# Edge features and one-hot rows in one tile of the message passes, six fetched columns in their last trip, and a bias added to x

## The edit

The last node tile has only 53 nodes. In the message passes its one-hot needs 64 rows, and 48 rows below it now hold the edge features of the fetched columns, as three bf16 parts of 16 rows; beside them stand 48 rows of edge weights in the split table. One product of 112 rows thus does what the last node tile's product and the separate edge feature product did. VectorE makes the 64 one-hot rows in each trip, three loads for each kind of group bring the 48 feature rows, and the last tile is no longer loaded from DRAM. The last trip of a message pass fetches 6 columns instead of 11, all in its last two groups, and GpSimd gathers the other 26 (21 before). The last but one trip stands out of TensorE's loop. The second buffer of source numbers moves into unused space of another array. The bias of GIN1's last layer is added to x by VectorE and no longer by a product of ones.

```diff
--- before.py
+++ after.py
@@ -181,11 +181,18 @@
 
     def fed(self, q):
 
-        return TILES[q][len(TILES[q]):] if self.k == 0 else TILES[q][len(TILES[q]) - KEPT if self.k == 1 else 1 if self.k < 5 else 0:]
+        n = len(TILES[q])
+        if self.k < 2:
+            return TILES[q][n - self.k * KEPT:]
+        return TILES[q][int(self.k < 5):n - self.mixes(q)]
+
+    def mixes(self, q):
+
+        return 2 <= self.k < 5 and q == len(TILES) - 1
 
     def by_scalar(self, q):
 
-        return TILES[q][len(TILES[q]) - KEPT:] if self.k == 0 else TILES[q][:len(TILES[q]) - len(self.fed(q))]
+        return TILES[q][len(TILES[q]) - KEPT:] if self.k == 0 else range(TILES[q].start, self.fed(q).start)
 
     def by_vector(self, q):
 
@@ -195,11 +202,12 @@
 TILES = [range(0, 7), range(7, 13), range(13, 19), range(19, NT)]
 UMAX = 12
 HOT, LESS, LAST = Hot((3, 3, 3, 3)), Hot((2, 3, 3, 3)), Hot((0, 0, 3, 3))
+MIXED = 64 + 3 * EF
 KEPT = 3
 KEEPING = 2
 SOURCED = 5
 STEP, TOP, PEAK = 4194304.0, 1024.0, 32.0
-PASSES = ([Pass(0, HOT, LAST), Pass(1, HOT, LAST)] + [Pass(2 + l, LESS, LESS) for l in range(NLAYER)]
+PASSES = ([Pass(0, HOT, LAST), Pass(1, HOT, LAST)] + [Pass(2 + l, LESS, LAST) for l in range(NLAYER)]
           + [Pass(5 + l, HOT, LAST, WG) for l in range(2)])
 BANKS_BEFORE = [sum((TRIPS - 1) * w.banks + w.last.banks for w in PASSES[:k]) for k in range(len(PASSES) + 1)]
 GATHERED = []
@@ -302,8 +310,9 @@
         ringQ = edge_side[:, 0:QRING * COLS * D].rearrange("p (s n) -> p s n", s=QRING)
         ringE = edge_side[:, QRING * COLS * D:][:, 0:ERING * cold_max * P // 2].bitcast(BF16).rearrange(
             "p (s n) -> p s n", s=ERING)
-        hot_features = nodes[:, 0:UMAX * P // 2].bitcast(BF16)
-        src_hot = [sb(f"src_hot{s}", [P, UMAX * P], I16) for s in range(2)]
+        mixed = nodes[:, 0:UMAX * P // 2].bitcast(BF16)
+        beyond = NT * 3 * D // 2
+        src_hot = [sb("src_hot", [P, UMAX * P], I16)[:], FM[7][:, beyond:beyond + UMAX * P // 2].bitcast(I16)]
         hot_stage = nodes[:, 0:TRIPS * UMAX].bitcast(I32)
         hot_stage_h = nodes[:, TRIPS * UMAX:TRIPS * UMAX * 3 // 2].bitcast(I16)
         zero_row = sb("zero_row", [P, WG])
@@ -359,8 +368,7 @@
         w12 = sb("w12", [P, 2, HID])
         w13 = sb("w13", [P, 2, D])
         c1 = sb("c1", [P, 4])
-        b13 = sb("b13", [1, 4, D])
-        ones_row = sb("ones_row", [1, P])
+        b13 = sb("b13", [P, D])
         centre = sb("centre", [D, D])
         off_mean = sb("off_mean", [P, 4])
         enc_w, enc_b = sb("enc_w", [D, P]), sb("enc_b", [P, 1])
@@ -394,7 +402,7 @@
 
             size = UMAX * P
             if way.k:
-                return [eighths(t * size, size) for t in range(NT)]
+                return [mixed if way.mixes(len(TILES) - 1) and t == NT - 1 else eighths(t * size, size) for t in range(NT)]
             small = [t for q in range(len(TILES)) for t in way.by_scalar(q)]
             large = [t for q in range(len(TILES)) for t in way.by_vector(q)]
             return [eighths(small.index(t) * size, size) if t in small else
@@ -456,7 +464,7 @@
         slot_open = [sem(f"slot_open{s}") for s in range(RING)]
         q_in = [sem(f"q_in{s}") for s in range(QRING)]
         ef_in = [sem(f"ef_in{s}") for s in range(ERING)]
-        hot_ef_in = sem("hot_ef_in")
+        hot_ef_in, mixed_ready = sem("hot_ef_in"), sem("mixed_ready")
         edge_product, edge_added = sem("edge_product"), sem("edge_added")
         edge_summed, clipped = sem("edge_summed"), sem("clipped")
         summed = sem("summed")
@@ -556,8 +564,7 @@
                 (g_a[:, l, 0:1], a[f"L3_gnn_a_src{l + 1}"].unsqueeze(1)),
                 (g_a[:, l, 1:2], a[f"L3_gnn_a_dst{l + 1}"].unsqueeze(1)),
                 (g_a[:, l, 2:3], a[f"L3_gnn_a_src{l + 1}"].unsqueeze(1))]
-        for j in range(4):
-            weight_loads.append((b13[:, j, :], a["L1_gnn_b3"].unsqueeze(0)))
+        weight_loads.append((b13[:], a["L1_gnn_b3"].partition_broadcast(P)))
 
         def store(eng, c):
 
@@ -590,7 +597,9 @@
                     if m - 2 < TRIPS:
                         sp.wait_ge(hot_ready, len(TILES) * (m - 1))
                     sp.wait_ge(lent_ready, len(TILES) * (m - 1))
-                sp.dma_start(src_hot[m % 2][:], hot_src[i:i + 1].rearrange("o e -> (o e)").partition_broadcast(P)
+                    if 2 * TRIPS <= m - 2:
+                        sp.wait_ge(mixed_ready, m - 1 - 2 * TRIPS)
+                sp.dma_start(src_hot[m % 2], hot_src[i:i + 1].rearrange("o e -> (o e)").partition_broadcast(P)
                              ).then_inc(src_hot_in[m % 2], 16)
 
             def load_edges(l, g):
@@ -606,9 +615,13 @@
                 if i:
                     sp.wait_ge(bank_done, BANKS_BEFORE[k] + i * way.banks)
                 groups = ef_mix[:, i * SPAN * P:(i + 1) * SPAN * P].rearrange("r (j x) -> r j x", j=GROUPS)
-                for h, js, n in way.unit(i).places():
-                    sp.dma_start(hot_features[:, n * P:(n + h * len(js)) * P].rearrange("r (j x) -> r j x", j=len(js)),
-                                 groups[:, js[0]:js[-1] + 1, (COLS - h) * P:]).then_inc(hot_ef_in, 16)
+                unit = way.unit(i)
+                for h, js, n in unit.places():
+                    for x in range(3):
+                        rows, from_row = slice(64 + x * EF, 64 + (x + 1) * EF), COMBOS.index((x, 0)) * EF
+                        sp.dma_start(mixed[rows, (unit.skip + n) * P:(unit.skip + n + h * len(js)) * P].rearrange(
+                            "r (j x) -> r j x", j=len(js)),
+                            groups[from_row:from_row + EF, js[0]:js[-1] + 1, (COLS - h) * P:]).then_inc(hot_ef_in, 16)
 
             def load_starts(l, g):
                 if g >= QRING:
@@ -626,10 +639,10 @@
                 if k < SOURCED:
                     if i == 0 and k:
                         load_sources(k, 2)
-                    if i + 3 < TRIPS:
-                        load_sources(k, i + 3)
                 for j in range(GROUPS):
                     g = i * GROUPS + j
+                    if k < SOURCED and i + 3 < TRIPS and j == (l is not None):
+                        load_sources(k, i + 3)
                     if l is not None:
                         if g + ERING < NG:
                             load_edges(l, g + ERING)
@@ -652,7 +665,8 @@
                     sp.wait_ge(hot_used, (len(TILES) - 1) * (m - 1) + q + 1)
                 else:
                     sp.wait_ge(bank_done, BANKS_BEFORE[k] + i * way.banks)
-                sp.dma_start(fed_tiles(way, q), kept[q][i * P:(i + 1) * P, (way.fed(q).start - TILES[q].start) * UMAX * P // 2:]
+                sp.dma_start(fed_tiles(way, q), kept[q][i * P:(i + 1) * P, (way.fed(q).start - TILES[q].start) * UMAX * P // 2:
+                                                                 (way.fed(q).stop - TILES[q].start) * UMAX * P // 2]
                              ).then_inc(hot_fed[q], 16)
 
             def feed_unit(k, i):
@@ -1105,6 +1119,9 @@
                 w, split, rest = way.width, split_of(way), rest_of(way)
                 if k != 2:
                     link(split_rows(split, rest, table, w))
+                if way.mixes(len(TILES) - 1):
+                    link(v.tensor_copy(split[64:MIXED, NT - 1].rearrange("p (y d) -> p y d", d=D),
+                                       w_e_parts[64:MIXED, :, (k - 2) * D:(k - 1) * D]))
                 v.tensor_copy(opener[:, 0:3 * w], split[:, 0]).then_inc(split_ready, 1)
                 v.wait_ge(split_ready, k + 1)
 
@@ -1127,7 +1144,7 @@
                 way = PASSES[0]
                 if x < len(way.by_vector(q)):
                     t = way.by_vector(q)[x]
-                    ins = v.tensor_scalar(hot_of(way)[t], src_hot[i % 2][:], node_f[:, t:t + 1],
+                    ins = v.tensor_scalar(hot_of(way)[t], src_hot[i % 2], node_f[:, t:t + 1],
                                           1.0 / PEAK, ALU.is_equal, ALU.mult)
                     if x == len(way.by_vector(q)) - 1:
                         ins.then_inc(hot_ready, 1)
@@ -1137,6 +1154,13 @@
                     start_piece(i, q)
                     for x in range(len(TILES[q])):
                         make_tile(i, q, x)
+
+            def make_mixed(l, i):
+
+                m = (2 + l) * TRIPS + i
+                v.wait_ge(src_hot_in[m % 2], 16 * (m // 2 + 1))
+                v.tensor_scalar(mixed[0:64], src_hot[m % 2][0:64], node_f[0:64, NT - 1:NT], 1.0 / PEAK, ALU.is_equal, ALU.mult
+                                ).then_inc(mixed_ready, 1)
 
             def take_products(k, i):
 
@@ -1200,6 +1224,8 @@
                     g = i * GROUPS + j
                     if j == PASSES[k].unit(i).first:
                         take_products(k, i)
+                        if i + 1 < TRIPS:
+                            make_mixed(l, i + 1)
                     s = slot_of(k, g)
                     rows, q = rows_of(k, g), ringQ[:, g % QRING, :]
```

(36 more changed lines are left out.)

## The computation

```python
# block 1 (GIN1)
agg = jax.ops.segment_sum(x[src], dst, num_segments=N)
h = jax.nn.relu((x + agg) @ W1 + b1)
h = jax.nn.relu(h @ W2 + b2)
return h @ W3 + b3
...
# block 2 (message network), E x 16 edge features
h = node_features @ enc_W + enc_b
for l in range(3):
    cat = jnp.concatenate([h[src], h[dst], edge_features], axis=-1)
    m = jax.nn.relu(cat @ msg_W1[l] + msg_b1[l]) @ msg_W2[l] + msg_b2[l]
    agg = jax.ops.segment_sum(m, dst, num_segments=n_nodes)
    h = _gru_cell(agg, h, gru_Wih[l], gru_Whh[l], gru_bih[l], gru_bhh[l])
...
x = _layernorm(x + block(x), axis=-1)      # after each block
```

## Where the time went without the edit

| | |
|---|---|
| time, median of 3 runs | 4516.22 us (4478.84 to 4554.41) |
| profiled execution, time and span | 4558.48 us, 4556.7 us |
| PE busy | 3153.3 us (69%), granted clock 0.796 |
| POOL busy | 2166.7 us (48%) |
| DVE busy | 1908.1 us (42%) |
| ACT busy | 1474.6 us (32%) |
| DMA moved | 706.12 MB, mean 155 GB/s |
| chain that ended last | PE 65%, issue 24%, DVE 5%, ACT 3% |
| of that, line 1698 (one-hot products) | 58% |

### Profiler output for the unedited kernel

How to read it: one execution, slowest core, us unless ns; L and a number is a source line. 1 busy time by engine, 2 the same in 40 slices (tenths; PEclk the granted TensorE clock), 3 DMA queues, 4 the chain that set the end, 5 groups by cost and what they waited for, 6 DMA issues and landing times.

```text
span 4556.7 us, 73637 instructions
## 1 busy us (share of the span) xinstructions
PE 3153.3 (69%) x28287; PEld 2605.2 (57%) x28287; DVE 1908.1 (42%) x6088; ACT 1474.6 (32%) x2641; POOL 2166.7 (48%) x2199
## 2 busy tenths in 40 slices
PE   5887656778667777557777557777658885387772
PEld 4766536657436566427656346666347784276762
DVE  3544532332223555435545534555423334233335
ACT  4544335545222222122222222222413333132323
POOL 4544434444443555354545354554355554634552
PEclk8888758878777888668888778888668896598985
DMA  3444525665325666326656246666145563355551
GB/s 113 147 143 134 148 83 171 236 209 187 108 79 165 210 214 212 105 82 213 208 191 212 85 142 195 194 215 196 29 123 177 179 199 100 81 165 163 173 164 49
DMA packets 334139, 706.12 MB, mean 155 GB/s; under 512 B 114515, under 2 KB 163357, under 8 KB 315388
## 3 DMA queue, kind: packets, MB, share of 16 engines
q1 hardware_dynamic: 239592, 554.84, 36.7%
q0 software_dynamic: 70016, 70.73, 7.9%
q10 hardware_dynamic: 24340, 78.40, 4.4%
HBM read 505.04 MB, written 198.70 MB: 154 GB/s over the span
## 4 chain that ended last, share of the span: by engine, by line
PE 65%; issue 24%; DVE 5%; ACT 3%; another core or an unknown queue 2%; DMA 1%; SPq 0%; POOL 0%; DVEq 0%; POOLq 0%; ACTq 0%
PE ps L1698 58%; PE ps L1649 3%; DVE ringG L1161 1%; ACT big L937 1%; PE ps L1658 1%; DMA big<-kept 1%; PE ps L1719 1%; DVE ringG L1262 1%; ACT ringG L902 0%; DVE edge_side L1161 0%; PE ps L1754 0%; PE ps L1612 0%; PE ps L1640 0%; PE ps L1687 0%
## 5 line engine op out<-in xcount | busy, mean ns | idle before, releaser
L1698 PE MATMUL ps<-big 128*128 128x192 bf16 (+1 forms) x25230 | 2710.2, 262 | 940.0 <-issue 933.8
L1698 PEld LDWEIGHTS ps<-big 128*128 128x128 fp8e4 (+1 forms) x25230 | 2290.6, 104 | 1312.3 <-issue 1238.1
L764 POOL DMA_INDIRECT ringG<-tab,src_i x1617 | 1583.9, 980 | 1632.8 <-issue 472.3
L882 ACT ACTIVATE big<-src_hot,node_minus 128x1536 fp8e4<-128x1536 int16 (+1 forms) x481 | 717.4, 1538 | 1362.8 <-remote 712.9
L1161 DVE SCALAR_TENSOR_TENSOR ringG<-ringG,same 128x64 f32<-128x64 f32 x2075 | 588.5, 284 | 642.3 <-ACT ringG L891 508.7
L1146 DVE TENSOR_TENSOR big<-big 128x704 f32<-128x704 f32 (+4 forms) x78 | 71.7, 919 | 1038.3 <-ACT big L849 947.5
L849 ACT COPY big<-ps 128x384 f32<-128x384 f32 (+2 forms) x459 | 202.8, 472 | 698.3 <-PE ps L1698 528.7
L764 POOL DMA_INDIRECT ringG<-in_x,src_i x266 | 271.3, 1020 | 279.4 <-DVE ringG L1161 195.4
L1161 DVE SCALAR_TENSOR_TENSOR edge_side<-edge_side,same 128x64 f32<-128x64 f32 x1245 | 350.0, 281 | 17.2
L1262 DVE SCALAR_TENSOR_TENSOR ringG<-ringG,expo 128x65 f32<-128x65 f32 x830 | 238.7, 288 | 157.2 <-ACT ringG L902 66.0
L1698 PE MATMUL ps<-opener,big 128*128 128x448 bf16 (+1 forms) x495 | 184.2, 372 | 77.1 <-DMA big<-kept 25.3
(11 more groups left out here) (262 smaller groups left out, 1641.1 us busy)
## 6 DMA issues: line engine op xcount, KB each, us to landing
big<-kept SPq DMA_DIRECT2D x117, 1152.0 KB
big<-kept SPq DMA_DIRECT2D x117, 960.0 KB
sums<-ringG SPq DMA_DIRECT2D x260, 256.0 KB
kept<-big ACTq DMA_DIRECT2D x91, 576.0 KB
edge_side<-q_at_start SPq DMA_DIRECT2D x156, 256.0 KB
big<-kept SPq DMA_DIRECT2D x26, 1344.0 KB
big<-kept SPq DMA_DIRECT2D x52, 576.0 KB
sums_w<-ringG SPq DMA_DIRECT2D x104, 264.0 KB
```

Of the source, the lines that this page charges most:

```text
L764: return pool.indirect_dma_start(out=out_ap, out_offset=None, in_=table, in_offset=bass.IndirectOffsetOnAxis(ap=index, axis=0))
L882: ins = nc.scalar.activation(needed(way, hot_of(way)[t]), needed(way, src_hot[m % 2]), ACT.Abs_reciprocal_sqrt, bias=node_minus[:, t:t + 1 ...
L1698: mm = pe.matmul(ps[:, b, 0:256 + n] if wide else ps[:, b, to:to + n], hot[t][:, u * P:(u + 1) * P], opener[:, 0:256 + n] if wide else spl ...
```

## Expected

The prediction took TensorE to bound the message passes. It summed 43 us from the trips, 30 us from the ends of passes and 2 us from the bias to 75 us, giving 4441 us, between 4390 and 4490.

## Timing with the edit

Run time went up by 3.0%.

| | before | after |
|---|---|---|
| time, median of 10 runs each | 4548.11 us | 4644.73 us |
| ratio, 95% interval | | 1.0297 (1.0243 to 1.0351) |
| span of the profiled execution | 4556.7 us | 4600.5 us |
| first take of a message pass to its end, sum of the three passes | 1501.5 us | 1591.8 us |
| mean of the eleven trips from the first take to the last but one | 40.7 us | 44.1 us |

A forecast was written before the change was run, and what follows sets the result against it.

The forecast's parts named there:

- The length of a trip was taken for TensorE's work: Message passes: bounded by TensorE, ten trips of about 40 us in 400 us, gather products busy 299.3 us, 91.7 us idle.
- idle share that comes with every product: Message passes: 91.7 us idle on 2693 products, so fewer products save about 0.4 us of some 1.2 us a trip.
- Vector, GpSimd and the queues run ahead of it within a trip: Message passes: these engines and queues stay ahead of TensorE; the new 64-partition one-hot falls into VectorE's waits.
- The rival that was named: Sync queue: six feature loads, not two, add 4.4 us in 39 trips, 172 us, 4613 us; over 2% slower 0.05.
- The five more gathers a pass run ahead: Message passes: GpSimd's five added gathers a pass run ahead; no time was booked for them.
- The end of a pass, set by VectorE: Last trip of a message pass: TensorE ends about 2528, VectorE at 2556, not 2566.04; 10 us a pass, 30 in all.
- The forecast's sum: End of a pass: six groups at 5.2 us and two takes of about 2 and 1.5 us from 2510.74 give 2556.
- The gain in the trips: Message passes: eleven 64-wide products fewer a trip save some 1.2 us, over 36 trips 43 us.
- The bias, in its direction: Bias of GIN1's last layer: product of 4.7 us becomes seven short additions on another engine, 2 us gained.

## Afterwards

### Why the prediction was wrong

The forecast was 4441 us, 75 us less than the 4516 us then known: 43 us from fewer products in the trips of the message passes, 30 us from the ends of the passes and 2 us from the bias. The time rose by 97 us, from 4548 to 4645 us.

**The main cause.** In the second part of a trip TensorE starves while GpSimd gathers, and after the change nearly every trip has its 21 gathers in one row: the last one ended within 30 us of the take (37 us where there were 26) in 32 of 33 trips, before the change in 10. In 400 us of the second pass TensorE's idle time rose from 9.2 to 13.8 us a trip, as much as the trips there grew (4.4 us). TensorE made 17 products in 16 us while the second half of the row ran, and 117 in the 12 us behind it. With 4 gathers a trip instead of 21, and all other transfers kept, its idle time was 0.0 us before 2509 products, trips took 23.9 us and the kernel 3812 us. With the last five gathers only held until TensorE had used the third piece of tiles, trips went from 44.1 to 37.3 us and the kernel to 4395 us, 0.956 of the one before the change. The gathers are needed for the starving but not enough: the first 11 of a row ran beside 161 products in 16 us, and the five held ones beside 120 in 12 us.

**Why the kernel before was less hit.** 14 of its 33 trips were under 39.5 us. In all 14 the last gather ended 30.8 us or more after the take, where a row without a break ends at about 29, because, as one such trip shows, the store whose landing frees their slot stood in the sync queue behind a tile load that waits for TensorE: a hold nobody had put there for that. It was no good hold every time: in nine other trips the last gather ended at 33.6 to 36.5 us, and those took 39.7 to 42.2 us. Putting the store ahead of the load, and nothing else, left two short trips of 33 and raised the mean trip from 40.7 to 42.4 us. After the change there is none under 39.5 us and the mean is 44.1 us. So the lost breaks are worth 1.7 of the 3.4 us. The other half is not theirs: it came back when the load of source numbers was put in its old place after the change (42.5 us a trip, 32 of 33 rows still unbroken).

**Steps that failed.**
- The length of a trip was taken for TensorE's work, with an "idle share that comes with every product": wrong. The idle 91.7 us in ten trips was spread over the products, and 0.4 us a trip of it booked as a gain. It belongs to the gathers: in the kernel after it rose to 124.4 us in nine trips, with fewer products. There a trip ended about 13 us after TensorE resumed, and it resumed 2.5 us after the last gather. The products that were taken away stood behind that point, and still the trip without its idle time took 30.6 us and not 30.8: the granted clock behind the starved part was 0.76 in the trip shown of after and 0.94 in the one of before. That the clock ate the saving is argued from these two trips, not shown.
- "Vector, GpSimd and the queues run ahead of it within a trip", and so were priced at nothing: wrong. GpSimd waited 154 us of 400 for VectorE's sums and none of the longer waits of another engine there names it, yet its activity was the cost. That was the missing rival. The rival that was named, six feature loads on the sync queue, is not it: six took 2.7 to 3.9 us of the queue in the second pass where two took 0.9 to 2.2 us, and with all six kept and the gathers held the kernel was faster than before the change.
- "The five more gathers a pass run ahead": they do, and so are made ahead of the last but one take, 26 in a row. That trip took 50.6 us in the second pass beside some 44.3 us for its neighbours, 6.3 us for 5 gathers of 1.25 us each. It took 45.3 and 50.0 us in the other two passes, and so 5 us more than the other trips in the mean of the three. That is about what six columns in place of eleven gain at the end: 50.0 to 45.5 us, with the tile of one-hot and feature rows in both kernels.

**Steps that held.**
- The end of a pass, set by VectorE: 10 us forecast, 55.3 to 45.4 us in the second pass, from which the forecast was made, and 7.8 us in the mean of three. The forecast's sum does not come out as written, though: six groups at 5.2 us and takes of 3.5 us are 34.7 us and would end the pass at 2545. The 2556 that it gives needs eight groups, and eight is what stands between the two marks, four in each of the last two trips.
- The gain in the trips, once the gathers are held in both kernels: 38.9 to 37.3 us, 1.6 us a trip where 1.2 was forecast. With that the change is worth 64 us by the traces, near the 75 us forecast. It was there and was overrun.
- The bias, in its direction: from the last take of the second GIN pass to the first of the message passes it took 189 us in the mean of five kernels with the additions and all gathers (187 to 192) and 195 us in four with the product (191 to 199), so 6 us and not 2. The stretch holds other work of the change too, and some of the 6 us may be noise.

**What stays open.** Each part alone makes the unbroken row the rule: the source load moved in the kernel before (30 of 33 trips, 42.4 us a trip), and the rest of the change with that load in its old place (32 of 33, 42.5 us and 0.994 of the time before). Open is what adds the other half, 44.1 us, when both are there, and why the same with eleven columns in the last trip gave 43.3 us and 1.024. A trip's pattern hangs on whether TensorE finishes its second piece before or after it starves, some 14 us after a take, and any lighter start of the trip seems to tip it; that is argued, not shown. Open too is how gathers starve TensorE, and why only from some 15 us after a take. The idle time has no releaser. It began beside transfers of 291 to 386 GB/s and went on when all of them together moved only 16 to 32 GB/s, so the bulk loads do not keep it up; whether they help to start it was not tested. The page "Runtime: NRT & Kernel Launch" of the Trainium skill, in "Instruction fetch mechanics", states that each engine's sequencer refills its instruction memory in blocks over a DMA queue of its own. Fetches kept waiting behind gathers would fit the picture, but this profile has a single packet of an instruction queue in the trip shown, and 118 and 73 packets of the two such queues in the whole of before, so no run here shows it.

### What to carry to other kernels

Idle time put down to "issue" is not the property of the products beside it: lay the windows of the other engines next to it and see with whose activity it begins and ends. An engine off the chain can set the time by when it is active, so before moving work on to it ask what runs beside it; here a row of 21 gathers went with 14 us of idle TensorE a trip, and 4 gathers with none. Where a stage has trips of two lengths, find out what separates them before changing it, and put the cause of the short ones into the program as a wait instead of leaving it to the order of a queue.

### What the runs showed of the hardware

- In the second half of a row of indirect gathers TensorE got one product through in 0.7 to 1.4 us, also while the 16 DMA engines were busy only 7 to 18%, and the profile names no releaser. With 4 gathers a trip it made 299 products in 24 us, 80 ns each. In the first half of the row it made 161 in 16 us.
- The granted clock fell from 1.00 to 0.50 (2.4 to 1.2 GHz) while products came that sparsely, and TensorE made its first dense products behind the row at 0.50 too (0.76 in the mean of the last window of the trip). So starvation costs a second time. The page "TensorE: Matmul & The Clock Gate" of the Trainium skill, in its Part 1, states that a gate sets the clock by how busy the engine has been; the trace agrees, with 0.50 from 2398 us to behind the resumption at 2408 us and 1.00 over the whole trip shown of the kernel with four gathers.
- Bulk loads alone did not hold TensorE: at 304 GB/s and a DMA share of 0.87 its busy time was 24.00 of 24.00 us.
